# One program without barriers, two attention batches prepared inside the first FFN, heads on two row groups

### Which function is being tuned?

```python
x = x + 0.5 * ffn(ln(x))        # 8 experts, the 2 best of each token, hidden 256:
                                #   (x w0 + b0) * silu(x w1 + b1), then w2, b2; weighted by softmax of the 2
x = x + attn(ln(x))             # on the left 64 columns: q, k, v, 16 heads of 4
                                #   softmax over the 256 keys, out 64 -> 128, + bo
x = x + 0.5 * ffn(ln(x))
```

### What does the change do?

The three blocks become one: each stage returns one function per engine, and these are called in order inside a single block. All tiles live side by side. `y_rows` is a tensor per part, so a gather needs only its own part. Batches 0 and 1 are prepared at given blocks of the first FFN (`BEFORE`, counted from its end). `qa` and `ka` hold heads 0 to 7 on rows 0 to 63 and heads 8 to 15 on rows 64 to 127, and each step alternates a column matmul and a row matmul of opposite halves. Value tiles have 5 columns instead of 32, so their bank is zeroed once. Constant rows, operands and maxima come in twice as many DMAs.

```diff
+    BEFORE = dict(marks=-30, stats0=-15, stats1=-13, norm0=-13, xT0=-12, project0=-11, rem0=-10, piece0=-9, norm1=-10,
+                  xT1=-9, pieces0=-7, operands0=-5, project1=-4, rem1=-3, piece1=-2)
...
+    def half(t, r):
+        return t[r * P // 2:(r + 1) * P // 2]
+    def row_unit(k):
+        r = 1 - k // HH
+        pair, qc = divmod(k % HH, 2)
+        return r * HH // 2 + pair, qc
...
-        for kc in range(2):
-            mm = pe.matmul(ps[:, SBK[h % 2], kc * S:(kc + 1) * S], ka[sl][:, h, kc * P:(kc + 1) * P],
-                           qa[sl][:, h, :], start=True, stop=True)
-        mm.then_inc(cols_ready, 1)
+        r, at = divmod(h, HH)
+        mm = pe.matmul(ps[:, SBK[h % 2], kc * S:(kc + 1) * S], half(ka[sl], r)[:, at, kc * P:(kc + 1) * P],
+                       half(qa[sl], r)[:, at, :], start=True, stop=True, tile_position=(r * P // 2, 0))
+        if kc:
+            mm.then_inc(cols_ready, 1)
...
+        r, at = divmod(2 * pair + j, HH)
+        mm = pe.matmul(ps[:, SA[n % len(SA)], j * S:(j + 1) * S], half(qa[sl], r)[:, at, qc * P:(qc + 1) * P],
+                       half(ka[sl], r)[:, at, :], start=True, stop=True, tile_position=(r * P // 2, 0))
...
-                mm = pe.matmul(ps[32 * j:32 * j + 32, O, (g % 2) * S:(g % 2 + 1) * S],
+                mm = pe.matmul(ps[32 * j:32 * j + DH + 1, O, (g % 2) * S:(g % 2 + 1) * S],
...
     def pe_step(pe, s, sl):
         for k in range(UR):
-            if valid(s - 2):
-                pe_cols(pe, s - 2, (sl - 2) % 4, k)
+            for i in range(2):
+                if valid(s - 2):
+                    pe_cols(pe, s - 2, (sl - 2) % 4, k, i)
+                if valid(s):
+                    pe_rows(pe, s, sl, k, i)
...
-            if valid(s):
-                pe_rows(pe, s, sl, k)
...
     def pool_gather(pool, b, t):
-        if b == t == 0:
-            pool.wait_ge(route["found"], 2 * SECOND)
+        part = group_part(b // 2)
+        if t == 0 and b == 2 * first_group(part):
+            pool.wait_ge(route["found"], 2 * (part + 1))
+            blocks["out_to"](pool, first_block(part + 1))
...
     def sp_max(sp, b, sl):
         wait(sp, mT_copied, b + 1)
         for i in range(KM - KP):
-            sp.dma_start(qa[sl][KP + i:KP + i + 1], mT[NH * i:NH * i + NH, :]).then_inc(m_in, 16)
+            for r in range(2):
+                at = NH * i + HH * r
+                sp.dma_start(half(qa[sl], r)[KP + i:KP + i + 1], mT[at:at + HH, :]).then_inc(m_in, 16)
...
+        for q in all_steps:
...
+            blocks["pe"](pe, q, own)
+            between["pe"](pe, q - own.stop)
```

More of the change, by code:

```diff
@@ L142, in macaron, with _ @@
         blocks = experts(nc, ctx, route, const, (w_table, w2_table, b_table, chosen), ps, x_rows, y_rows, y_tokens)
+        attn_loaded, kq_zeroed = (ctx.enter_context(nc.semaphore(f"first_{n}")) for n in ("attn_loaded", "kq_zeroed"))
         attn = attention(nc, ctx, xs, ident, identb, wqk, wv, wo, bo_sb,
[L144 to L151, removed]
+                         neg_half, kq_dram, ps, route, blocks, y_rows, attn_loaded, kq_zeroed)
+        first = first_ffn(nc, ctx, xs, x_dram, const, numbers_i, numbers, identb, (w_table, w2_table, b_table, chosen),
+                          dict(w0=w0T, w1=w1T, w2=w2T, b2=b2, wq=wqT, wk=wkT, wv=wvT, wo=woT, bo=bo, gate_w=gate_wT,
+                               gate_b=gate_b, b0=b0T, b1=b1T),
+                          (wqk, wv, wo, bo_sb), x_rows, kq_dram, ps, route, blocks, attn["before"], attn_loaded, kq_zeroed)
+        with ExitStack() as late:
+            attn["allocate"](late)
+        y = ctx.enter_context(nc.sbuf_tensor("second_y", [P, NB, 2, 2, P], F32))
+        second = second_ffn(nc, ctx, xs, y, out_dram, y_tokens, route, blocks, attn["x_updated"])
+        block = ctx.enter_context(nc.Block())
+        @block.tensor
+        def _(pe):
+            first["pe"](pe)
+            attn["pe"](pe)
+            second["pe"](pe)
+        @block.scalar
+        def _(act):
+            first["act"](act)
+            attn["act"](act)
+            second["act"](act)
+        @block.gpsimd
+        def _(pool):
+            first["pool"](pool)
+            attn["pool"](pool)
+            second["pool"](pool)
+        @block.vector
+        def _(dve):
+            first["dve"](dve)
+            attn["dve"](dve)
+            second["dve"](dve)
+        @block.sync
+        def _(sp):
+            first["sp"](sp)
+            attn["sp"](sp)
+            second["sp"](sp)
 def router(nc, c, xs, const, b_table, ps, x_rows):
@@ L574, in experts @@
     m, expert, start, owner = {}, {}, {}, {}
[L576 to L591, removed]
+    for n, shape, dt in (("x", [P, XR, 2, XCOLS], F32), ("w", [P, WR, WCOLS], F32), ("xT", [P, 2, SLOTS], F32),
+                         ("silu", [P, 2, CH, SLOTS], F32), ("act", [P, 2, CH, SLOTS], F32), ("y_tokens", [P, YR, 2, P], F32),
+                         ("first", [P, 2, 2], F32), ("row", [P, 2, 2], F32), ("more", [P, 2, 2], F32),
+                         ("weight", [P, IR, 2], F32), ("to", [P, IR, 2], U32)):
+        m[n] = c.enter_context(nc.sbuf_tensor(f"experts_{n}", shape, dt))
     def steps(ffn):
@@ L886, in turn, with misc_bank @@
         return (g, odd * UR + k) if 0 <= g < GROUPS - 1 else (g, None)
+    def misc_bank(name, b):
+        return MISC_A if b >= 2 else MISC_B
     def misc_uses(s, bank):
+        if s < 0:
+            return [(name, [(semaphore, s + 3)]) for name, semaphore in (("xT", xT_done), ("project", rem_done))
+                    if bank == MISC_B]
         uses = []
@@ L924, in pe_rows @@
[L924 to L929, removed]
-        n = UR * b + k
[L931 to L937, removed]
+        before = [u for i in range(-2, s) for u in misc_uses(i, bank)]
@@ new lines, in misc_free, with pe_cols @@
+        before += itertools.takewhile(lambda u: u[0] != name, misc_uses(s, bank))
+        first_free = [(blocks["y_copied"], LAST)] if bank == MISC_A else [(route["cols_done"], SECOND)]
+        for semaphore, value in before[-1][1] if before else first_free:
+            wait(eng, semaphore, value)
+    def half(t, r):
[4 more added lines that the diff above has]
+        return r * HH // 2 + pair, qc
+    def pe_cols(pe, b, sl, h, kc):
+        n = NH * b + h
+        if kc == 0:
+            if h == 0:
+                wait(pe, m_in, 64 * (b + 1))
+            if not first(n, 2):
+                wait(pe, exp_done, n - 1)
+        r, at = divmod(h, HH)
[3 more added lines that the diff above has]
+            mm.then_inc(cols_ready, 1)
@@ new lines, in pe_rows @@
+    def pe_rows(pe, b, sl, k, j):
+        pair, qc = row_unit(k)
+        n = UR * b + k
+        if j == 0:
+            if k == 0:
+                wait(pe, ops_in, 16 * 12 * (b + 1))
+                if first(b, 4):
+                    wait(pe, ones_in, 32 * (b + 1))
+            if not first(n, len(SA)):
+                wait(pe, max_done, n - len(SA) + 1)
+        r, at = divmod(2 * pair + j, HH)
+        mm = pe.matmul(ps[:, SA[n % len(SA)], j * S:(j + 1) * S], half(qa[sl], r)[:, at, qc * P:(qc + 1) * P],
+                       half(ka[sl], r)[:, at, :], start=True, stop=True, tile_position=(r * P // 2, 0))
+        if j:
+            mm.then_inc(rows_ready, 1)
@@ L941, in pe_values @@
             wait(pe, v_copied, b + 1)
+            if first(b):
+                pe.wait_ge(o_zero, 1)
         wait(pe, exp_done, NH * b + NJ * (g + 1))
@@ L1159, in pool_piece2, with pool_slots_init @@
         nc.gpsimd.tensor_tensor(kqp[:, 2, :], rem[:], kqp[:, 1, :], ALU.subtract).then_inc(pieces_ready, 1)
[L1161 to L1169, removed]
+    def pool_slots_init(pool):
+        for i in range(4):
+            pool.memset(qa[i].bitcast(U32), 0).then_inc(zeroed, 1)
+            pool.memset(ka[i].bitcast(U32), 0).then_inc(zeroed, 1)
+        for i in range(VR):
+            pool.memset(va[i][:, :, :, DH:DH + 1], 1.0).then_inc(v_init, 1)
     def pool_step(pool, s, sl):
@@ L1311, in sp_operands @@
         wait(sp, pieces_out, 16 * (b + 1))
[L1312 to L1324, removed]
+        for r in range(2):
+            heads = slice(r * HH * S, (r + 1) * HH * S)
+            kq = kq_dram[b].rearrange("a i (d h) t -> a i d (h t)", d=DH)[:, :, :, heads]
+            kv, qv = (half(t[sl], r).rearrange("p h t -> p (h t)") for t in (ka, qa))
+            at = 0
+            for n in (3, 2, 1):
+                sp.dma_start(kv[at:at + n * DH, :], kq[0:n, 0]).then_inc(ops_in, 16)
+                at += n * DH
+            at = 0
+            for piece, n in enumerate((3, 2)):
+                sp.dma_start(qv[at:at + n * DH, :], kq[piece, 1].unsqueeze(0).broadcast_to([n, DH, HH * S])).then_inc(ops_in, 16)
+                at += n * DH
+            rows = kq_dram[b].rearrange("a i (d h) t -> (a i d) (h t)", d=DH)[5 * DH:5 * DH + KM - at, heads]
+            sp.dma_start(qv[at:KM, :], rows).then_inc(ops_in, 16)
     def sp_max(sp, b, sl):
```

(264 more changed lines are left out.)

616 lines of the change are left out of this document (182 added, 434 removed).

### What did one profiled run look like?

The page is one execution under the profiler, slowest core; times in us unless marked ns, Lnnn a source line. Parts: engine busy times, 40 slices in busy tenths (PEclk is TensorE's granted clock), DMA queues, the critical chain, the costliest instruction groups (busy, mean ns, idle before and its releaser), DMA issues. The chain is left out here.

```text
span 733.3 us, 14456 instructions
## 1 busy us (share of the span) xinstructions
PE 577.8 (79%) x4460; PEld 437.2 (60%) x4460; DVE 420.4 (57%) x1547; ACT 370.6 (51%) x866; POOL 389.1 (53%) x467
## 2 busy tenths in 40 slices
PE   3428997999971157999898989899987698999940
PEld 2417887989960023555556565656554587898940
DVE  6664462333321067887888888887862464444425
ACT  2004543555530113777676767676776355565620
POOL 4778660000007788666567676551522467766653
PEclk9999999999995555999999999999999699999985
DMA  8537665544511111221122222111100446555528
GB/s 290 168 117 243 196 200 162 196 160 145 196 44 37 51 53 60 62 64 61 50 61 67 64 66 63 52 50 51 34 17 16 140 154 218 183 175 174 174 79 301
DMA packets 65026, 86.01 MB, mean 117 GB/s; under 512 B 11096, under 2 KB 46648, under 8 KB 64152
## 3 DMA queue, kind: packets, MB, share of 16 engines
q1 hardware_dynamic: 52184, 63.29, 26.7%
q0 software_dynamic: 8640, 17.97, 7.5%
q10 hardware_dynamic: 4128, 3.83, 1.6%
HBM read 31.85 MB, written 30.56 MB: 85 GB/s over the span
## 5 line engine op out<-in xcount | busy, mean ns | idle before, releaser
L1228 DVE TENSOR_REDUCE attn_nm<-ps 128x2 f32<-128x512 f32 x256 | 166.9, 683 | 40.2 <-PE ps L935 38.6
L703 DVE SCALAR_TENSOR_TENSOR experts_act<-ps,route_cols,experts_silu 128x256 f32<-128x256 f32 x170 | 81.7, 483 | 156.2 <-ACT experts_silu L667 156.0
L1043 ACT ACTIVATE attn_pt<-ps 128x512 f32<-128x512 f32 x256 | 144.8, 593 | 50.9 <-PE ps L920 49.4
L635 PE MATMUL ps<-experts_xT,experts_w 128*128 128x256 f32 x680 | 169.7, 393 | 0.0
L411 POOL DMA_INDIRECT x_rows<-route_xn,route_rows x128 | 124.8, 975 | 67.3 <-issue 35.2
L635 PEld LDWEIGHTS ps<-experts_xT,experts_w 128*128 128x128 f32 x680 | 125.6, 195 | 15.0
L935 PE MATMUL ps<-attn_ka,attn_qa 128*128 128x256 bf16 x512 | 104.3, 292 | 23.4 <-DMA attn_qa<-kq_pieces 14.1
L667 ACT ACTIVATE experts_silu<-ps,route_cols 128x256 f32<-128x256 f32 x170 | 80.5, 474 | 75.8 <-PE ps L635 75.4
L920 PE MATMUL ps<-attn_qa,attn_ka 128*128 128x256 bf16 x512 | 99.1, 278 | 9.4 <-ACT attn_pt L1043 6.5
L646 PE MATMUL ps<-w_table,experts_act 128*128 x680 | 100.7, 284 | 1.6 <-ACT experts_y_tokens L684 0.9
L739 POOL DMA_INDIRECT y_tokens<-experts_y_tokens,experts_to x78 | 74.7, 957 | 40.1 <-ACT experts_y_tokens L684 24.5
(11 more groups left out here) (170 smaller groups left out, 715.7 us busy)
## 6 DMA issues: line engine op xcount, KB each, us to landing
experts_w<-w_table SPq DMA_DIRECT2D x85, 256.0 KB, 2.7
experts_x<-x_rows SPq DMA_DIRECT2D x85, 132.0 KB, 2.2
y_rows<-experts_y_tokens SPq DMA_DIRECT2D x46, 128.0 KB, 1.7
x_rows<-no_rows SPq DMA_DIRECT2D x24, 132.0 KB
kq_pieces<-attn_kqp SPq DMA_DIRECT2D x16, 192.0 KB, 2.1
x_rows<-route_xn,route_rows POOLq DMA_INDIRECT x128
second_y<-y_tokens SPq DMA_DIRECT2D x8, 256.0 KB, 6.8
second_y<-y_tokens ACTq DMA_DIRECT2D x8, 256.0 KB, 7.1
```

Source lines behind the costliest of these rows:

```text
L635: mm = pe.matmul(ps[:, q % 2 * 2 + k, w * SLOTS:(w + 1) * SLOTS], m["w"][:, q % WR, at + k * P:at + (k + 1) * P], m["xT"][:, q % 2], start ...
L703: nc.vector.scalar_tensor_tensor(out=m["act"][:, q % 2, k], in0=ps[:, q % 2 * 2 + k, SLOTS:2 * SLOTS], scalar=route["col"](part, at, CH + ...
L1043: nc.scalar.activation(pt[:, g % 2, j, :], ps[:, SBK[h % 2], :], ACT.Exp, scale=SCALE).then_inc(exp_done, 1)
L1228: nc.vector.tensor_reduce(nm[:, qc, 2 * pair:2 * pair + 2], ps[:, SA[(UR * b + k) % len(SA)], :].rearrange("p (j t) -> p j t", t=S), AX.X, ...
```

### What were the times without the change?

| what | before |
|---|---|
| median of 3 runs | 733.32 us (732.66 to 735.02) |
| profiled execution, its own time | 734.99 us |
| span of the profile | 733.3 us |
| busy PE / DVE / ACT / POOL | 577.8 / 420.4 / 370.6 / 389.1 us |
| mean granted TensorE clock | 0.918 of full |

### Did it help?

Change in run time: -5.5%.

| what | before | after |
|---|---|---|
| median | 734.46 us (732.66 to 738.04, 10 runs) | 693.27 us (690.64 to 699.31, 10 runs) |
| ratio, 95% interval | | 0.9445 (0.9418 to 0.9471) |
| profiled execution, span | 733.3 us | 693.2 us |
| mean granted TensorE clock | 0.918 | 0.912 |

What follows compares the result with a forecast made beforehand. Only latency was taken to bound the kernel between the first FFN and steady attention, where reduces and exponentials soon hold the step. The sum: 733.3 − 40 − 13 − 3 = 677 us, range 655 to 700.

Steps and rivals of the forecast that it cites:

- the preparation of two batches under the first FFN: Gap between first FFN and steady attention: chain for batches 0 and 1 moved under the FFN, net 40 us saved.
- Its price in the FFN's blocks, charged at 4 us: First FFN: stats, transposes and projections of two batches, in order inside TensorE-bound blocks, cost 4 us.
- The end of attention, 3 us: Start of second FFN: with no barrier its first rows are loaded ahead, saving 3 us of TensorE's 4.05 us wait.
- Values of 5 columns, nothing: Attention's value matmuls: 5 columns stream as many elements as before, so no time is gained.
- I take 0.8 us a step, 13 us over 16 batches: Steady attention: column and row score matmuls may run together on two row groups, saving 0.8 us a step, 13 us.
- the way to a slower kernel: Attention steps: half-row matmuls do not overlap, interleaving adds waits, 3 us a step, giving 738 us; slower by over 0.3%: 0.04.

### Why was the prediction right, and where its sum was not?

The forecast was 677 us with 655 to 700 as its range; measured were 693.27 us, from 734.46 (ratio 0.9445). The way and the main cause were right. That the time fell inside the range is owed to its width: one term of the sum, 13 us, came out with the other sign.

- **Main cause: the preparation of two batches under the first FFN.** It was to save about 40 us. Right: the first score matmul came at 217.9 us instead of 258.8. With the preparation alone put back behind the FFN, and all else of the change kept but the order of GpSimd's first operations, the kernel took 728.33 us with its first score matmul at 257.2: by the ratios (0.9891 and 0.9445) 33 of the 41 us go with it.
- **Its price in the FFN's blocks, charged at 4 us**, was 2.1: the last block's copy started at 218.01 instead of 215.87 us.
- **The end of attention, 3 us.** Right in kind: TensorE's idle time ahead of the second FFN's first matmuls fell from 4.05 us, spent waiting for the DMA of its rows, to 1.39 us without such a wait; the stage behind the last column matmul became 1.7 us shorter.
- **Values of 5 columns, nothing.** Right: 16 of them take 1.05 us at full clock, as against 1.07.
- **The step that failed: "I take 0.8 us a step, 13 us over 16 batches"** from letting column and row matmuls run together. They do run together (a column and a row matmul both start at 340.08 us, the next two at 340.20), and in eight steps TensorE is busy 122.2 instead of 132.1 us. Yet from first to last column matmul attention took 277.3 us instead of 273.4. Together with the steps above this is the whole sum: 733.3 - 42.3 (first column matmul at 245.9 instead of 288.2) + 3.9 - 1.7 = 693.2.

From a gain of 13 us to a loss of 3.9 it is 17 us. Two things stand behind them: holds of VectorE, worth 5 to 7 us and shown by a run, and a lower clock of TensorE, read from the traces and not tested alone.

First, once the preparation was early, GpSimd's work of a step fell at another time against VectorE's. A small routing sum on VectorE now met GpSimd's bias and scaling, and took up to 1.83 us instead of 0.17 while these ran; small operations that take so much longer are the holds. With that VectorE stage alone moved one reduce earlier the kernel took 688.54 us, 4.8 us less than the change (ratio 0.9380 against 0.9445), at no better clock; from first to last column matmul it took 270.4 us, 3.0 less than before the change instead of 3.9 more. Moved later instead, into GpSimd's work, in a kernel with 128-row matmuls, it cost about 5 us (692.98 against 690.05; ratios 0.9427 and 0.9358, whose intervals overlap a little). And with the preparation put back, the same eight steps took 141.1 instead of 149.7 us, with no small operation above 0.7 us. By the traces holds made up about 6.2 us of the eight steps after the change and 1.7 us there, so 4.5 of these 8.6 us; why the rest went is not shown.

Second, the clock. With every head on all 128 rows, and column and row matmuls still alternating, the kernel took 690.05 us (ratio 0.9358, 0.9303 to 0.9413); with half rows and the hold mostly gone it took 688.54 (0.9380, 0.9359 to 0.9401). The intervals overlap: over the whole kernel half rows gained nothing that these runs can tell. But they lowered the granted clock, in the steady part from 1.00 to 0.91. Where a step with half rows ran at full clock and without a hold, in the kernel with the preparation put back, it took 16.85 us, against 17.88 for the same step on 128 rows: about 1 us less, a little more than the 0.8 us of the prediction. At a clock of 0.90 the same kernel needed 17.78. This rests on one step at full clock; no run changed the clock alone. The tail, where only column matmuls are left, agrees: it took 29.0 us at a clock of 0.88 and 25.9 at full clock, and at 0.94 it took 28.1 with half rows and 28.4 on 128 rows (the two kernels with the VectorE stage moved), so there the time goes with the clock and not with the rows.

TensorE's busy time as such counts for less than it looks: it fell by 9.9 us in eight steps, while VectorE was busy 123 to 128 of the stretch's 141 to 150 us either way, the kernel before included. The Trainium skill's page "TensorEngine Tiling (Array Packing)", section "Performance Considerations", warns that tiling speeds up TensorE but not the evacuation of PSUM, the memory that matmuls write; these rows agree, VectorE's part being such evacuation for the most part (83.7 of its 127.7 us after the change are the reduces that read PSUM).

What did help is the alternation, which the prediction named as the way to a slower kernel. Half-row matmuls in the old order took 707.25 us. On 128 rows it is worth 0.4 to 0.5 us a step: with holds equally short (about 0.5 us in two steps), eight steps took 143.5 us alternating and 147.4 us in the kernel before. The kernel with 128 rows and the old order took 696.79 us, with longer holds in most of its steps; in the two steps where its holds were as short it needed 36.73 us, against 35.86 for the same two steps alternating. Why half rows in the old order lose so much, at a clock of 0.82, stays open.

### What carries over to other kernels?

Work that is only latency between two stages, a chain of gathers, norms and trips through DRAM, is best hidden under the stage ahead of it; it is paid for in a few inserted operations. After such a move look at the steady part again with a fresh eye: the same instructions now meet at other times, and small VectorE operations can fall on GpSimd's large ones. And read the granted clock along with TensorE's busy time: matmuls that ran two at a time cut the busy time here, but at a lower clock, and over the whole kernel no gain was left that could be told.

### What did the runs show of the hardware?

- A VectorE sum of 128 x 8 elements took 0.17 us, or 1.83 us when two GpSimd operations (0.73 and 1.04 us) ran back to back; in three of four such meetings in eight steps it did not get in between the two. In the fourth it took 0.59 us, and the next small operation 1.02 instead of 0.16.
- Score matmuls on 64 rows ran at a mean granted clock of 0.91 in the steady part where the same schedule on 128 rows had 1.00. The traces show full and half clock only; by the mean clock, half-clock time was 2 x (1 - 0.912) x 693.2 = 122 us with half rows and 2 x (1 - 0.949) x 687.6 = 70 us with all rows.
- A step with half rows took 16.85 us at full clock and 17.78 us at a mean of 0.90, in the same kernel.
